# Another order of TensorE's turn in the joined exit and second projection: the head mean last, projection and rows first

## What was changed

TensorE's steps keep their lags and all their waits; only the order in which they stand in a turn is another. Before, a turn was rows, head variance, projection, first variance, head mean, first mean, mix, mean square. After, it is projection, rows, first variance, head variance, first mean, mix, mean square, head mean.

```diff
@@ mamba_exit, block.tensor @@
             lagged(pe,TILES,[mean_square,mix,lambda i,p:nm.pe_mean(pe,i,p),lambda i,p:nm.pe_var(pe,i,p),project,head_mean,lambda i,p:hm.pe_var(pe,i,p),head_rows,spare,spare,spare],
-                   order=(7,6,4,3,5,2,1,0))
+                   order=(4,7,3,6,2,1,0,5))
```

## The computation

```python
# end of _mamba2, per group of 16 channels
y = y * jax.lax.rsqrt(jnp.mean(y * y, -1, keepdims=True) + 1e-05) * rms_w
ym = y @ W_out
...
ym = ym + skip_scale * xs
ym = _layernorm(ym, ln_w, ln_b)
out = ym @ proj_w + proj_b
...
x = x + out                                   # the residual
t = _to_tokens(x)
# the next attention, first lines, on _ln_t(t)
h = (x_flat @ W_gat).reshape(M, HEADS, NUM_EXPERTS)
a_src = (h * att_src).sum(-1)
a_dst = (h * att_dst).sum(-1)
```

## The kernel as it stood

| what | value |
|---|---|
| time, median of 3 runs | 17137.53 us |
| profiled execution, its own time | 17131.34 us |
| its span in the profile | 17129.6 us |
| mean granted clock of TensorE, share of full | 0.719 |
| the stage of the change: first mean square, last rows (starts) | 10756.7 us, 11492.1 us |
| window 11100 to 11400 us: PE, DVE, ACT, POOL busy | 244.41, 149.78, 189.13, 119.33 us |
| granted clock in that window | 0.95 |

### Profiler output for the unedited kernel

How to read it: one execution, slowest core, us unless ns; L and a number is a source line. 1 busy time by engine, 2 the same in 40 slices (tenths; PEclk the granted TensorE clock), 3 DMA queues, 4 the chain that set the end, 5 groups by cost and what they waited for, 6 DMA issues and landing times. The chain is left out here.

```text
span 17129.6 us, 239888 instructions
## 1 busy us (share of the span) xinstructions
PE 7147.2 (42%) x88554; PEld 3992.8 (23%) x88554; DVE 7700.2 (45%) x12056; ACT 4700.6 (27%) x8157; POOL 9317.9 (54%) x9811
## 2 busy tenths in 40 slices
PE   0169830135221221237799999771211221221216
PEld 0123310023111110113355555331111111111115
DVE  9979657654111111136699999541111111111126
ACT  0123233322110110127666666550110110110104
POOL 0012477777777777762011111347777777777765
PEclk9579865567665665668899999985655655665658
DMA  1011221134222222234311111442222222222227
GB/s 49 0 48 45 60 69 20 21 89 123 70 61 53 60 63 52 60 93 149 103 52 51 52 52 50 133 131 51 63 59 52 63 59 53 63 62 53 59 65 233
DMA packets 940099, 1174.31 MB, mean 69 GB/s; under 512 B 369892, under 2 KB 584900, under 8 KB 919876
## 3 DMA queue, kind: packets, MB, share of 16 engines
q1 hardware_dynamic: 396964, 576.07, 10.4%
q10 hardware_dynamic: 225888, 444.68, 7.6%
q0 software_dynamic: 316480, 142.21, 7.0%
HBM read 638.87 MB, written 523.25 MB: 68 GB/s over the span
## 5 line engine op out<-in xcount | busy, mean ns | idle before, releaser
L1007 POOL DMA_INDIRECT g_got<-table,g_ring x8192 | 7739.3, 945 | 2518.8 <-issue 2488.7
L1310 DVE TENSOR_TENSOR g_z<-g_gs,g_wide 128x512 f32<-128x512 f32 x64 | 44.0, 687 | 5356.3 <-DMA g_gs<-rows 5356.3
L1048 PE MATMUL g_ffn<-g_xn,g_w 128*128 128x512 f32 x1024 | 559.0, 690 | 3967.3 <-ACT g_hid L1062 3936.9
L1266 ACT ACTIVATE g_wide<-g_z 128x512 f32<-128x512 f32 x64 | 38.5, 602 | 6075.2 <-DVE g_z L1310 6075.2
L1048 PE MATMUL g0s_turn<-g_xn,g_w 128*128 128x512 f32 x1024 | 558.2, 689 | 2665.5 <-ACT g0s_ei L1062 2664.4
L573 POOL DMA_INDIRECT m2b_got<-dst,k_blki x256 | 261.0, 1020 | 2009.8 <-DVE m2b_le L585 1951.1
L1048 PEld LDWEIGHTS g_ffn<-g_xn,g_w 128*128 128x128 f32 x1024 | 191.2, 215 | 4289.0 <-ACT g_hid L1062 4190.3
L1048 PEld LDWEIGHTS g0s_turn<-g_xn,g_w 128*128 128x128 f32 x1024 | 190.8, 215 | 2986.8 <-ACT g0s_ei L1062 2917.4
L573 POOL DMA_INDIRECT cb_got<-dst,k_blki x256 | 251.3, 982 | 724.7 <-DVE cb_le L585 652.7
L1067 DVE TENSOR_TENSOR g_y<-g_ffn,g_b 128x512 f32<-128x512 f32 x256 | 177.0, 691 | 994.1 <-PE g_ffn L1054 962.3
L311 DVE TENSOR_TENSOR g0s_keys<-g0s_keys,g_wide 128x1024 f32<-128x1024 f32 (+1 forms) x354 | 460.4, 1301 | 356.8 <-ACT g_wide L449 356.8
(11 more groups left out here) (460 smaller groups left out, 19525.5 us busy)
## 6 DMA issues: line engine op xcount, KB each, us to landing
g_got<-table,g_ring POOLq DMA_INDIRECT x8192
ffn<-g_y ACTq DMA_DIRECT2D x128, 1024.0 KB, 4.9
g_yin<-ffn SPq DMA_DIRECT2D x128, 1024.0 KB, 6.6
rows<-g_got SPq DMA_DIRECT2D x512, 192.0 KB, 1.9
g_gs<-rows ACTq DMA_DIRECT2D x64, 1536.0 KB, 6.4
state<-g_out ACTq DMA_DIRECT2D x64, 1536.0 KB, 5.4
g_xn<-xn ACTq DMA_DIRECT2D x128, 256.0 KB
g_xin<-x SPq DMA_DIRECT2D x128, 256.0 KB
```

Source lines behind the costliest of these rows:

```text
L1007: pool.indirect_dma_start(self.got[:,par,k,:],None,self.table,bass.IndirectOffsetOnAxis(ap=self.ring[:,par,k:k+1].bitcast(u32),axis=0)).th ...
L1048: TE.matmul(self.hP[:,f,:],self.w1[:,e,f*P:f*P+P],self.xs[:,par,:],start=True,stop=True).then_inc(self.up,1)
```

## Expected

The prediction took a ScalarE-VectorE loop of 11.29 us a turn as the exit stage's limit. A new loop of 12.9 us, taken as 13.25, adds 1.95 us a tile, 125 us over 64 tiles: 17,262 us, range 17,205 to 17,315.

## On the chip

Slower: a run takes 2.1% more time than it did.

| | before | after |
|---|---|---|
| time, median of 3 runs, us | 17137.53 | 17488.66 (17488.22 to 17511.21) |
| profiled span, us | 17129.6 | 17486.9 |
| the stage: first mean square to last rows (starts), us | 10756.7 to 11492.1, 735.4 | 10762.3 to 11851.0, 1088.7 |
| steady turn, one scaling of y to the next, us | 11.29 | 17.07 |
| granted clock, 11100 to 11400 us | 0.95 | 0.70 |

The changed kernel is slower: the ratio is 1.021 (95% interval 1.0196 to 1.0224), 351.1 us. The stage grew by 353.3 us, which is all of it. The steady turn is the mean over the starts of the scaling of y (the `m_yn` rows) between 10,890 and 11,400 us.

A forecast was written before the change was run, and what follows sets the result against it.

The forecast's parts named there:

- The new loop: Joined exit stage: scaling of y, mix, mean square, head mean, centring and back; 12.9 us a turn, 1.65 more than before.
- the sum: Joined exit stage: lengths of scaling, mix, mean square, head mean, centring and return to the next scaling, 12.9 us together.
- The allowance for a slow mix: Joined exit stage: the mix seemed about 0.9 us longer one turn earlier, giving 13.8 us; 13.25 was taken.
- A second loop: Joined exit stage: from the affine through TensorE's whole turn to the centring; much the same length, should not add.
- The opposite case: Joined exit stage: TensorE's idling holds the turn; filling it gains up to 120 us, 17,017 us; chance of over 0.2% faster 0.07.

## Review

### Why the prediction was wrong

The kernel was forecast slower, by a new loop, at 17,262 us with a range of 17,205 to 17,315; it took 17,488.66. The direction and the forecast loop were right, but another loop came to set the turn, and the term that was missing is larger than the one forecast.

- **The new loop: right.** The forecast was that the head mean, put behind the mix and the mean square, has to wait for the scaled and squared y of its turn, while VectorE's centring and through it ScalarE wait for the head mean. It gave 12.9 us a turn by the sum, against 11.29 before. With TensorE's idle time filled by products that serve nothing, so that the clock stayed at 1.00, the changed order ran at 12.72 us a turn, and with the head mean moved alone six turns, before the clock fell for good, lasted 12.6 to 12.8 us. The sum was a little high: from the mean square to the head mean it is 1.82 us in the filled kernel, where 1.95 was forecast, and from the head mean to the centring 1.06 where it was 1.22. With the head mean put back ahead of the mix, and all else of the change kept, the turn was 11.40 us and the kernel within 0.1% of before.
- **The allowance for a slow mix: wrong in what it was.** A mix of 1.98 us in one turn of the kernel before raised the forecast from 12.9 to 13.25 us. It was no scatter of the mix, but the clock. This is that mix, then two turns of the kernel before: the window, its length, the busy time of PE, PEld, DVE, ACT and POOL, the granted clock, the DMA share and GB/s.

```profile
11208.58 1.98 PE L2251 MATMUL m_oP<-m_yn,m_wo 128*64 128x512 f32 x4
...
11240.00:11251.30 11.30, 8.91 (x26) 3.42 (x26) 5.69 (x9) 7.10 (x12) 4.48 (x5) 1.00 0.47 152
11251.30:11262.60 11.30, 10.02 (x26) 3.88 (x26) 5.67 (x9) 7.08 (x12) 4.49 (x5) 0.85 0.44 137
```

Turns with every product at full clock stand beside turns with a clock of 0.85 and products of up to 1.9 us, and both kinds last 11.3 us: the slower products are not on the loop that set the turn of the kernel before. This row was the warning that the clock of this stage falls easily.
- **The failed step: "A second loop, from the affine through all of TensorE's turn to the centring, comes to much the same length and should not add."** At full clock this holds: TensorE's turn in the filled kernel is 12.72 us with 0.17 us of waiting for the scaled y in it, so this loop is about 12.55 us long. But its products were priced at full clock, and that did not hold. The change lets TensorE idle for 4.1 us in one piece, from the head mean to the affine (VectorE's scale and shift, which the projection reads), and behind that the granted clock is 0.50 (1.2 GHz) from the projection to the first mean. These five steps, projection, rows, the two variances and the first mean, stretch from 4.76 to 8.83 us, all of them on that second loop, and the turn becomes 17.07 us. It no longer hangs on the scaled y: in the turn read, y is scaled at 11215.33 us and its mix starts at 11219.45.
- **The opposite case, that filling TensorE's wait for the copied rows gains 120 us: wrong.** The wait was gone and the kernel slower. Nor did another place for the head mean gain: with the first mean drawn into that wait and the head mean right behind it, ahead of the mix, the kernel took 17,169.90 us beside 17,155.11 for before. TensorE's wait was not what held the turn.

The main cause of the measured 351 us is therefore twofold. About 105 us come from the order itself: the head mean behind the mix and the mean square, 12.72 us a turn instead of 11.29. About 246 us come from TensorE's clock, which is at half behind the 4.1 us of idle time that the new order leaves in each turn: the same order with that time filled ran at a clock of 1.00 and took 104.8 us more than before, not 351.1. By the stage's lengths in the profiles it is 99.6 and 253.7 us (735.4 before, 835.0 filled, 1088.7 changed). The part of the change that puts projection and rows first costs 19.5 us alone (ratio 1.0010, 1.0000 to 1.0019). Beside the moved head mean it costs far more: the head mean moved alone cost 140 us, so this part adds the other 211. The traces show what differs: with the head mean moved alone 5.4 us of a turn ran at half clock, and rows and head variance stood ahead of that stretch; with both moves it is 8.8 us, with these two steps in it. That this is because the idle time is in one piece was not tested by itself.

The Trainium skill describes this on its page "TensorE: Matmul & The Clock Gate", in the section "HAM oscillation — how this bites in real kernels": when the wait between two bursts of products is long enough to throttle the clock again, every burst starts at the lower clock, and the cost comes with each tile instead of once. This case's trace agrees: 0.50 behind the waits of 4.1 us, in both turns read, and a first mean of 1.91 us instead of 1.02 in the steady turns.

### What to carry to other kernels

In a ring of engines, an early step whose result another engine waits for must not be put behind steps that wait for that engine's last work of the same turn; follow the loop once around before filling an idle stretch. And when a step is moved onto or along the path, price TensorE's products at both clock levels, and ask where its idle time will collect: the half clock behind one wait of 4.1 us a turn cost more than twice what the longer loop did, and filling the wait with products that serve nothing gave that back.

### What was not expected of the hardware

- The clock fell although TensorE was busy for three quarters of the time: in the changed kernel it was busy 226.12 of 300 us, at a clock of 0.70.
- It came back late. In the changed kernel some 8.8 us of products almost without a gap (8.78 us busy of 8.80, and 8.76 in the next turn) ran at 0.50 before it rose.
- Two short waits did it as well. With the head mean moved alone TensorE waited 0.9 and 1.2 us in a turn on average (26.1 and 34.7 us over 29 waits each), with the four small products of the rows and the head variance between them (1.99 us busy of 3.10), and the next 5.4 us ran at 0.50 in the windows shown. Yet with the head mean put back ahead of the mix the projection waited longer, 2.3 us a turn on average (79.1 us over 35 waits, the longest 2.7), and the mean clock stayed at 0.94: only every third turn had slow products. The length of the single wait does not tell these two apart; what does was not tried.
